# Later rotation, a ring of five buffers and re-timed weight loads in an eight-core transformer layer

**Profile.** How to read it: one execution, slowest core, us unless ns; L and a number is a source line. 1 busy time by engine, 2 the same in 40 slices (tenths; PEclk the granted TensorE clock), 3 DMA queues, 4 the chain that set the end, 5 groups by cost and what they waited for, 6 DMA issues and landing times.

```text
span 677.3 us, 14927 instructions; the slowest of 8 cores (665.7 to 677.3 us)
## 1 busy us (share of the span) xinstructions
PE 605.8 (89%) x4898; PEld 280.9 (41%) x4992; DVE 346.4 (51%) x679; ACT 418.3 (62%) x498; POOL 148.2 (22%) x227
## 2 busy tenths in 40 slices
PE   0786799999999999769989899987999999999997
PEld 0343344444444444324434444434444444544443
DVE  2573454544545454425535455657796634834406
ACT  2773677777677677648778786455427746643260
POOL 4003040121121220411311101334330430703400
PEclk9999799999999999979989999999999999999999
DMA  8959304040040140473141002850275020200203
GB/s 181 244 178 176 47 20 55 25 55 27 22 55 20 29 54 25 65 92 56 29 54 30 26 26 65 208 134 1 55 128 100 32 94 0 95 32 23 102 1 124
DMA packets 44474, 47.16 MB, mean 70 GB/s; under 512 B 24432, under 2 KB 34672, under 8 KB 44400
## 3 DMA queue, kind: packets, MB, share of 16 engines
q0 software_dynamic: 23552, 14.68, 17.0%
q1 hardware_dynamic: 20416, 30.44, 14.4%
q10 hardware_dynamic: 432, 1.08, 0.5%
HBM read 44.08 MB, written 8.39 MB: 77 GB/s over the span
## 4 chain that ended last, share of the span: by engine, by line
PE 68%; DMA 11%; DVE 9%; issue 5%; SPq 4%; ACT 2%; DVEq 0%; ACTq 0%
PE psP L301 12%; PE psO L362 10%; PE psS L355 9%; DMA swp<-qraw 7%; PE psS L472 6%; PE psS L488 6%; PE psP L325 4%; PE psS L480 4%; PE psO L480 4%; SPq L953 4%; PE psP L309 3%; DMA ax<-x 3%; PE psO L472 2%; PE psO L488 2%; DVE qraw L668 2%
## 5 line engine op out<-in xcount | busy, mean ns | idle before, releaser
L581 ACT ACTIVATE er<-psS 128x1024 bf16<-128x1024 f32 (+1 forms) x288 | 276.4, 976 | 115.2 <-PE psS L355 91.8
L911 POOL TENSOR_SCALAR_AFFINE_SELECT em<-er 128x256 bf16<-128x256 bf16 x128 | 53.9, 438 | 322.1 <-ACT er L581 276.7
L362 PE MATMUL psO<-vsb,er 128*128 128x65 bf16 x1920 | 107.7, 194 | 4.9 <-DVE aoi L728 4.7
L355 PE MATMUL psS<-qt,kt 64*128 64x512 bf16 (+3 forms) x640 | 109.7, 355 | 2.1 <-ACT er L581 0.9
L362 PEld LDWEIGHTS psO<-vsb,er 128*128 128x128 bf16 x1920 | 77.7, 98 | 53.9 <-issue 50.7
L301 PE MATMUL psP<-h1t,wq 128*128 128x512 bf16 x229 | 69.6, 386 | 13.4 <-DVE qraw L668 10.0
L668 DVE CAST qraw<-psP 128x512 bf16<-128x512 f32 x61 | 42.0, 688 | 72.5 <-PE psP L301 71.3
L301 PE MATMUL psP<-h1t,wk 128*128 128x512 bf16 x235 | 66.0, 379 | 5.6 <-DVE qraw L668 2.8
L355 PEld LDWEIGHTS psS<-qt,kt 64*128 64x128 bf16 x640 | 28.6, 93 | 94.8 <-issue 89.3
L685 DVE TENSOR_TENSOR swp<-swp,sinb 128x512 bf16<-128x512 bf16 x61 | 26.7, 438 | 70.5 <-DMA swp<-qraw 70.2
L939 POOL TENSOR_TENSOR ax<-ax,vtmp 128x512 f32<-128x512 f32 x24 | 39.8, 1685 | 88.2 <-DVE vtmp L867 88.2
(11 more groups left out here) (93 smaller groups left out, 752.1 us busy)
## 6 DMA issues: line engine op xcount, KB each, us to landing
ax<-x SPq DMA_DIRECT2D x16, 512.0 KB, 7.2
out<-ax SPq DMA_DIRECT2D x16, 512.0 KB, 2.7
swp<-qraw SPq DMA_DIRECT2D x244, 32.0 KB, 1.9
xri<-x SPq DMA_DIRECT2D x9, 512.0 KB, 7.9
wvsb<-wv POOLq DMA_DIRECT2D x16, 128.0 KB, 8.9
wk<-wk POOLq DMA_DIRECT2D x8, 256.0 KB, 5.3
wq<-wq POOLq DMA_DIRECT2D x8, 256.0 KB, 5.9
wosb<-wo POOLq DMA_DIRECT2D x8, 256.0 KB, 5.5
```

What stands on the lines that cost most here:

```text
L355: ins = t.matmul(psS[n % 2][:, 512 * h + c0:512 * h + c0 + 512 - r0], kt[p % 2][64 * h:64 * h + 64, 128 * J:128 * J + 128], qt[p % 2][64 * ...
L362: return t.matmul(psO[:, 512 * h + 65 * b:512 * h + 65 * b + 65], weights, vsb[:, 1040 * J + 130 * p + 64 * h:1040 * J + 130 * p + 64 * h ...
L581: a.activation(er[n % 4][:, :].rearrange("p (a b) -> p a b", a=2)[:, :, 0:w], psS[n % 2][:, :].rearrange("p (a b) -> p a b", a=2)[:, :, 0: ...
L911: g.affine_select(em[d][:, :].rearrange("p (a b) -> p a b", a=2), er[n % 4][:, :].rearrange("p (a b) -> p a b", a=2)[:, :, c0:c0 + 128], [ ...
```

**Timings so far.**

| | before |
|---|---|
| time, median of 3 runs | 675.27 us (673.35 to 675.68) |
| profiled execution, its own time | 678.67 us |
| its span, slowest core (core 4) | 677.3 us |
| PE busy | 605.8 us (89%) |
| ACT busy | 418.3 us (62%) |
| DVE busy | 346.4 us (51%) |
| POOL busy | 148.2 us (22%) |
| chain that ended last | PE 68%, DMA 11%, DVE 9%, issue 5% |
| DMA `swp<-qraw` | 244 of 32 KB, median 1.9 us to landing, longest 10.0 us |
| packets of the software queue (POOL's loads) | 23552, 14.68 MB |

**Computes.**

```python
x = x + attn(layernorm(x))      # q, k rotated; softmax(q k^T / 8, causal) v; then @ Wo + bo
x = x + ffn(layernorm(x))
# ffn: xr = mu_r*x + (1-mu_r)*x_prev;  xk = mu_k*x + (1-mu_k)*x_prev
#      sigmoid(xr @ W_r.T) * (square(relu(xk @ W_k.T)) @ W_v.T)
# rotation of a head: (x1*cos - x2*sin, x1*sin + x2*cos)
```

**Modification.** The rotation comes six steps after a group is finished (seven where the step falls on certain places) in place of four, and `qraw` and `swp` become rings of five for all groups (before: three, with three further buffers for the first pair). In the first stage the rotations of groups 2 and 3 leave the tile loop and come behind the last tile's statistics, and tile 1 is transposed one step later. The second half of Wv and the slices of pair 1 are loaded after 15 normalised tiles (before: 11). The k and q slices of a pair are loaded in two units instead of one, the eight pieces of Wo in units 16 to 27 rather than all in pair 4, and the loads of bo and of the two mix vectors are moved behind later copies. The arrays in HBM are laid out so that a slice of Wq or Wk is 128 rows of 1024 contiguous elements (before: 1024 runs of 128), and a half of Wv is one block.

```diff
-TR_AT = {0: (0, 1)}
-TR_AT.update({tt: (tt + 1,) for tt in range(1, TT - 1)})
+TR_AT = {0: (0,), 1: (1, 2)}
+TR_AT.update({tt: (tt + 1,) for tt in range(2, TT - 1)})
...
-            ROTATE_AT[_n + 4] = _user[1:]
+            ROTATE_AT[_n + (7 if (_n + 7) % SP in (3, 9, 20, 35) else 6)] = _user[1:]
...
+    qraw = [sb(f"qraw{k}", [128, 512], BF16, ROPE + 8192 + 1024 * k if k < 3 else QK + 2048 * k + 2048) for k in range(5)]
+    swp = [sb(f"swp{k}", [128, 512], BF16, ROPE + 11264 + 1024 * k if k < 3 else QK + 2048 * k + 3072) for k in range(5)]
...  (rotate)
-                if e < 6:
-                    v.wait_ge(s_swp0[e], 64)
-                else:
-                    v.wait_ge(s_swp[e % 3], 64 * (e // 3 - 1))
+                v.wait_ge(s_swp[e % 5], 64 * (e // 5 + 1))
...  (dve, first stage)
-                if j - 6 in GROUPS_AT:
-                    rotate(0, GROUPS_AT[j - 6])
+                if j == 12:
+                    v.wait_ge(s_rot, 2 * 16)
+                if j in (12, 13):
+                    rotate(0, j - 12)
             row_shift(TT - 1, 1, s_rs, TT, s_nb)
             value_evacuate(13)
             project_evacuate(0, 5)
+            rotate(0, 2)
             value_evacuate(15)
-            rotate(0, 4)
-            rotate(0, 5)
+            for g in range(3, 6):
+                rotate(0, g)
...  (pool)
-                    g.dma_start(dst[p % 2][:, :].rearrange("p (a b) -> p a b", a=8),
-                                bass.AP(src, 128 * p, [[1024, 128], [131072, 8], [1, 128]])).then_inc(s_wqk[p % 2], 16)
+            def load_slice(p, dst, src):
+
+                g.dma_start(dst[p % 2][:, :], src[p, :, :]).then_inc(s_wqk[p % 2], 16)
...
-            g.wait_ge(s_h1, 11)
+            g.wait_ge(s_h1, TT - 1)
             load_values(1)
-            load_pair(1)
+            load_slice(1, wk, wk_t)
+            load_slice(1, wq, wq_t)
...
+            WO_AT = (16, 19, 20, 23, 24, 25, 26, 27)
...
-                    if p == 4 and ic >= 1 and 3 * (ic - 1) + k < CC:
-                        if ic == 1 and k == 0:
-                            g.wait_ge(s_pmm, SLOT["v", 15, 1] + 1)
-                        load(wo, wo_t, 3 * (ic - 1) + k, s_wo)
-                if ic == 2 and p < NP - 2:
+                if ic in (1, 2) and p < NP - 2:
                     g.wait_ge(s_pmm, SLOT["qk", p, 7] + 1)
-                    load_pair(p + 2)
+                    load_slice(p + 2, (wk, wq)[ic - 1], (wk_t, wq_t)[ic - 1])
+                if u in WO_AT:
+                    g.wait_ge(s_pmm, SLOT["v", 15, 1] + 1)
+                    load(wo, wo_t, WO_AT.index(u), s_wo)
...  (sync)
-                if e >= 9:
-                    sy.wait_ge(s_rope, e - 2)
-                elif e >= 6:
-                    sy.wait_ge(s_rope, e - 5)
+                if e >= 5:
+                    sy.wait_ge(s_rope, e - 4)
```

More of the change, by code:

```diff
@@ L126, in _build_nc @@
     x_t = nc.dram_tensor("x", [T, C], F32, kind="ExternalInput")
-    wq_t = nc.dram_tensor("wq", [C, C], F32, kind="ExternalInput")
-    wk_t = nc.dram_tensor("wk", [C, C], F32, kind="ExternalInput")
-    wv_t = nc.dram_tensor("wv", [C, C], F32, kind="ExternalInput")
+    wq_t = nc.dram_tensor("wq", [NP, 128, C], F32, kind="ExternalInput")
+    wk_t = nc.dram_tensor("wk", [NP, 128, C], F32, kind="ExternalInput")
+    wv_t = nc.dram_tensor("wv", [2, C, 512], F32, kind="ExternalInput")
     wo_t = nc.dram_tensor("wo", [C, C], F32, kind="ExternalInput")
@@ L134, in _build_nc @@
     wvt_t = nc.dram_tensor("wvt", [C, C], F32, kind="ExternalInput")
-    mur_t = nc.dram_tensor("mur", [C], F32, kind="ExternalInput")
-    muk_t = nc.dram_tensor("muk", [C], F32, kind="ExternalInput")
+    mur_t = nc.dram_tensor("mur", [128, 8], F32, kind="ExternalInput")
+    muk_t = nc.dram_tensor("muk", [128, 8], F32, kind="ExternalInput")
     out_t = nc.dram_tensor("out", [T, C], F32, kind="ExternalOutput")
@@ L167, in _build_nc @@
     sinb = sb("sinb", [128, 2048], BF16, ROPE + 4096)
-    qraw = [sb(f"qraw{k}", [128, 512], BF16, ROPE + 8192 + 1024 * k) for k in range(3)]
-    swp = [sb(f"swp{k}", [128, 512], BF16, ROPE + 11264 + 1024 * k) for k in range(3)]
+    qraw = [sb(f"qraw{k}", [128, 512], BF16, ROPE + 8192 + 1024 * k if k < 3 else QK + 2048 * k + 2048) for k in range(5)]
+    swp = [sb(f"swp{k}", [128, 512], BF16, ROPE + 11264 + 1024 * k if k < 3 else QK + 2048 * k + 3072) for k in range(5)]
     qcos = sb("qcos", [128, 512], BF16, ROPE + 14336)
@@ L185, in _build_nc @@
           + [sb("ax15", [128, 1024], F32, QK + 12288)])
-    q0raw = qraw + [sb(f"q0raw{g}", [128, 512], BF16, AO + 16384 + 2048 * g) for g in range(3, 6)]
-    q0swp = swp + [sb(f"q0swp{g}", [128, 512], BF16, AO + 17408 + 2048 * g) for g in range(3, 6)]
     xring = [sb(f"xri{i}", [128, 1024], F32, AO + 4096 * i) for i in range(4)]
@@ L205, in _build_nc @@
     dmix = sb("dmix", [128, 4096], BF16, WO)
[L207 to L211, removed]
     def x_tile(j):
@@ L250, in _build_nc @@
                                                  sem("s_wkt"), sem("s_wvt"))
-        s_swp = [sem(f"s_swp{k}") for k in range(3)]
-        s_swp0 = [sem(f"s_swp0{g}") for g in range(6)]
+        s_swp = [sem(f"s_swp{k}") for k in range(5)]
         s_ax = [sem(f"s_ax{i}") for i in range(TT)]
@@ L667, in project_evacuate @@
                 v.wait_ge(s_pmm, i + 1)
-                v.tensor_copy(raw_rows(8 * p + g)[:, :], psP[i % 2][:, :]).then_inc(s_pev, 1)
+                v.tensor_copy(qraw[(8 * p + g) % 5][:, :], psP[i % 2][:, :]).then_inc(s_pev, 1)
             def rotate(p, g):
@@ L674, in rotate @@
                 cols = slice(512 * tch, 512 * tch + 512)
-                qr, sw = raw_rows(e), swapped_rows(e)
+                qr, sw = qraw[e % 5], swp[e % 5]
                 v.wait_ge(s_pev, SLOT["qk", p, g] + 1)
@@ L702, in dve @@
                     value_evacuate(j - 4)
-                if j == 9:
-                    v.wait_ge(s_rot, 2 * 16)
                 if j - 4 in GROUPS_AT:
                     project_evacuate(0, GROUPS_AT[j - 4])
-                if j - 6 in GROUPS_AT:
-                    rotate(0, GROUPS_AT[j - 6])
+                if j == 12:
+                    v.wait_ge(s_rot, 2 * 16)
+                if j in (12, 13):
+                    rotate(0, j - 12)
             row_shift(TT - 1, 1, s_rs, TT, s_nb)
@@ L879, in load @@
                 g.dma_start(dst[:, 1024 * cb:1024 * (cb + 1)], src[128 * cb:128 * (cb + 1), :]).then_inc(s_w, 16)
-            def load_pair(p):
-                for dst, src in ((wk, wk_t), (wq, wq_t)):
-                    g.dma_start(dst[p % 2][:, :].rearrange("p (a b) -> p a b", a=8),
-                                bass.AP(src, 128 * p, [[1024, 128], [131072, 8], [1, 128]])).then_inc(s_wqk[p % 2], 16)
+            def load_slice(p, dst, src):
+                g.dma_start(dst[p % 2][:, :], src[p, :, :]).then_inc(s_wqk[p % 2], 16)
             def load_values(half):
@@ L889, in load_values @@
                     g.dma_start(wv[:, 1024 * cb + 512 * half:1024 * cb + 512 * half + 512],
-                                wv_t[128 * cb:128 * (cb + 1), 512 * half:512 * half + 512]).then_inc(s_wv[half], 16)
+                                wv_t[half, 128 * cb:128 * (cb + 1), :]).then_inc(s_wv[half], 16)
             load_values(0)
-            load_pair(0)
+            load_slice(0, wk, wk_t)
+            load_slice(0, wq, wq_t)
             g.memset(bass.AP(vsb, 64, [[16640, 128], [130, 128], [1, 1]]), 1.0).then_inc(s_ones, 1)
-            g.wait_ge(s_h1, 11)
+            g.wait_ge(s_h1, TT - 1)
             load_values(1)
-            load_pair(1)
+            load_slice(1, wk, wk_t)
+            load_slice(1, wq, wq_t)
             def bias(a):
@@ L946, in swap @@
                 sy.wait_ge(s_pev, SLOT["qk", p, g] + 1)
-                if e >= 9:
-                    sy.wait_ge(s_rope, e - 2)
-                elif e >= 6:
-                    sy.wait_ge(s_rope, e - 5)
-                landed = s_swp0[e] if e < 6 else s_swp[e % 3]
+                if e >= 5:
+                    sy.wait_ge(s_rope, e - 4)
                 for d0, s0 in ((0, 32), (32, 0), (64, 96), (96, 64)):
-                    sy.dma_start(swapped_rows(e)[d0:d0 + 32, :], raw_rows(e)[s0:s0 + 32, :]).then_inc(landed, 16)
+                    sy.dma_start(swp[e % 5][d0:d0 + 32, :], qraw[e % 5][s0:s0 + 32, :]).then_inc(s_swp[e % 5], 16)
             for j in range(TT):
@@ L966, in sync @@
                     swap((j - 11) // 2 + 1)
[L967 to L970, removed]
             for e in range(4, 64):
                 swap(e)
+                if e == 10:
+                    sy.dma_start(bob[:, :], bass.AP(bo_t, 0, [[0, 128], [1, 1024]])).then_inc(s_bo, 16)
+                if e == 18:
+                    sy.dma_start(murb[:, :], mur_t[:, :]).then_inc(s_mu, 16)
+                    sy.dma_start(mukb[:, :], muk_t[:, :]).then_inc(s_mu, 16)
             def reload(a):
@@ L1003, with _by_pair @@
      for h in range(H)])
+def _by_pair(w):
```

(11 more changed lines are left out.)

**Predicted.** The prediction took PE to bound the kernel (605.8 of 677.3 us busy). Its terms, 10.5 + 15 - 1 = 24.5 us saved, gave 651 us, with a range of 642 to 661.

**Outcome.** Run time went down by 2.9%.

The changed kernel takes 655.65 us (median, 654.56 to 656.2), the kernel before 675.47 us in the runs beside it; the ratio is 0.9708, with a 95% interval of 0.9682 to 0.9735. The profiled execution of the changed kernel took 654.56 us, that of before 678.67 us. Executions in which the cores of one die showed a lower granted clock and took longer are left out of every time in this document.

The account below looks back on a forecast made before the run.

Parts of the forecast that it names:

- Pairs 4 to 6: Attention, pairs 4 to 6: copy waits cost PE 11.3 us and half clock 5 us; 15 of these 16 us regained.
- The end of the first stage: PE hole at 62 to 71 us: 8.6 us of wait and about 2 us of half clock regained, 10.5 us.
- its small term: Start of attention: second half of Wv loads later, first filler comes late, POOL issues ten loads before masks; costs 1 us.
- The loads: Later first-stage loads; Wo and slices no longer arriving together, fewer packets than 23552 in pairs 4 to 6; no separate size.

**Why the prediction was right, and which of its sizes were off.**

**The main cause.** The kernel is faster because VectorE, which works in program order, meets far fewer rotations before the copies that they read have landed. With the rotation alone put back to four steps after its group, the kernel took 672.6 us, where two kernels that keep it later, each with a part of the loads as before, took 656.42 and 654.74 us on the same chip: the later rotation is worth 16.2 us (672.6 - 656.42). VectorE's wait for copies, from 270 to 389 us on the slowest core, was 45.1 us with the rotation put back and 2.9 us in the changed kernel. With the rotations of the first stage alone put back between the tiles' statistics it took 661.48 us: that order is worth 5.1 us beside the later loads (661.48 - 656.42). The two make 21.3 us of the 21.8 us between the kernel before (678.2 us there) and 656.42 us. The changed kernel itself was not run on that chip, so 656.42 us stands in for it. The copies did not become quicker: with the new order and every load as before, the slowest copies of pairs 4 to 6 still took 5.4 to 7.5 us, by core (4.6 to 8.0 before), and the kernel took 655.88 us.

**Pairs 4 to 6: right in mechanism, and in size on the core that was read.** The forecast was that VectorE's wait for copies there (46.2 us) was what held back the evacuations that TensorE needs, and that two or three more steps would cover most copies, for 15 us. The wait fell to 2.9 us, the clock stayed at 1.00, and these pairs went from 134.55 us on the slowest core to 119.17 us, 15.4 us less.

What the forecast did not name is that quiet copies held VectorE too, and that a hold can make the next one. Before, on core 4 (start, length, instruction, wait ahead of it):

```profile
341.93 0.43 DVE L685 TENSOR_TENSOR swp<-swp,sinb 128x512 bf16<-128x512 bf16 x1 [4.68 <-DMA swp<-qraw]
...
342.80 0.69 DVE L668 CAST qraw<-psP 128x512 bf16<-128x512 f32 x1
...
343.73 0.41 DVE L679 TENSOR_TENSOR qcos<-qraw,cosb 128x512 bf16<-128x512 bf16 x1
347.37 0.42 DVE L685 TENSOR_TENSOR swp<-swp,sinb 128x512 bf16<-128x512 bf16 x1 [3.22 <-DMA swp<-qraw]
```

```profile
343.61 2.41 SPq L953 DMA_DIRECT2D swp<-qraw  x4
```

The first rotation waits 4.68 us, so the evacuation behind it is late, and the next rotation begins at once, at 343.73 us. Its copy is a quiet one, but SyncE takes 2.41 us to issue its four DMAs, and it is ready only 3.88 us after the evacuation has ended: VectorE holds for another 3.22 us. Of the 19 waits of this core between 265 and 415 us, 4 ended 3.9 us after their evacuation in this way. Landing alone (1.9 us at the median) is thus not what a rotation has to wait out.

**The end of the first stage: right in mechanism, its small term too small.** The forecast was that the last tiles' statistics come free of a rotation whose copy took 9.99 us, for 10.5 us less 1 us for the later load of Wv. Attention does start 12.7 us sooner (70.4 us in place of 83.1, slowest cores). But from there to the end of the second of the pair's four units it takes 16.5 to 19.0 us over the cores, in place of 14.4: beside the late loads of Wv and pair 1 the copy of group 5 takes 6.53 us, VectorE holds, TensorE stands for 2.79 us, and the granted clock is 0.50 until past 85 us. With these loads earlier it took 14.4 us on every core. The term put at 1 us is thus 2.1 to 4.6 us, and it came by VectorE's wait for a copy, where the forecast had a late first filler and masks behind POOL's loads. Net, the slowest cores gained 8.1 us (12.7 - 4.6) for the 9.5 us forecast.

**The loads: wrong, though the sum did not show it.** The prediction also gave credit to loads that start later, no longer arrive together and have fewer packets. With every load at its old place and in its old layout the kernel took 655.88 us (ratio 0.9656, interval 0.9628 to 0.9684), and the changed kernel beside it 656.57 us (0.9673, 0.9642 to 0.9704): beside the new order the loads are worth nothing that can be measured. Without the later rotation, spreading them only moved the holes: pair 4 took 40.6 to 44.1 us in place of 44.1 to 50.1, pair 6 took 43.8 to 46.7 in place of 40.4 to 41.2.

**The sum.** The forecast was 24.5 us less, 651 us; measured were 19.8 us less (675.47 - 655.65). The sum was read from the slowest core of one execution, which took 678.67 us, 3.2 us over the median; that of after took 654.56 us, 1.1 us under it. Between these two executions the difference is 24.1 us; the 4.3 us left over are the choice of execution. The holes differ from core to core: pairs 4 to 6 took 125.6 to 134.5 us before, and the core that was read had the longest. At the median core they lost 9.1 us, less than the forecast 15, and the way to the end of the second unit of pair 0 lost 9.0 us (96.5 to 87.5 us), 18.1 us together of the 18.9 us between the median spans. That the 15 us came out so closely on the core that was read is in part luck.

**What stays open.** Whether five steps would do, whether the ring of five is needed for six, and what the later transpose of tile 1 is worth by itself was not tried. Nor was the first stage's order put back with the loads as before, so what it is worth there is not shown.

**What to carry to other kernels.**

For an engine that works in program order, the place of a small copy's consumer is to be judged by the time from the producer's end to the copy's arrival, issue included, and by its slow cases, not by the median landing (1.9 us): here a quiet copy took 3.88 us in all, and one of 10.0 us was among those of pairs 4 to 6. Not every case must be covered: six or seven steps, estimated at 1.1 us each (119.17 us for 108 steps), left 2.9 us of waits. In this kernel moving the consumer back behind work that is ready did more than making the copy's surroundings quieter. A load that is moved out of one hold can make another where it arrives. A gain that is read off the slowest core should be checked on the median core too, where holes differ from core to core.

**What the runs showed of the hardware.**

- Contiguous slices cut the packets of the software queue from 23552 to 9216 for the same 14.68 MB, but the time that they took only from 17.0% to 16.2% of the 16 engines (of spans of 677.3 and 653.0 us: by an estimate from these, 115 and 106 us). The issue of a slice of Wk on GpSimd fell from 902 to 551 ns.
- A copy of 32 KB between rows of SBUF lands in 1.9 us at the median in every run; beside the loads of POOL one took 6.53 us (changed kernel), 8.84 us (rotations of the first stage as before) and 9.99 us (before).
- In the changed kernel TensorE stood for 2.79 us, until 79.66 us. The granted clock was at its lower level, 0.50 (1.2 GHz), when it went on, stayed there while it was busy throughout, and was 1.00 (2.4 GHz) again by 86 us. With the second half of Wv loaded earlier this hole was not there, and the clock was 1.00 from 78 to 82 us.
- With the holes gone, the eight cores ended within 1.8 us of each other in the profiled execution, where they lay 11.6 us apart; with the later rotation alone put back to four steps they lay 10.2 us apart. The spread thus came with the holds on copies, and not from the work.
